# Feed-forward of a fused layer: three PSUM banks for its first matrix, a shorter sum of squares, and dequantised rows written at another place

## The chip, the cores and the metric

The kernel runs on all 8 cores of one Trainium2 chip. Every core runs the same program on two sequences of its own (2 x 2048 tokens of 1024 features); the cores exchange nothing. The metric is the device time of the slowest core in microseconds. The figures of single instructions come from one profiled execution of that core.

## The reference, cut to what matters

```python
x = x + attn(layernorm(x))            # local window attention and a latent branch, both gated
x = x + ffn(layernorm(x))

def qlora_linear(x, q, scale, bias, la, lb):
    w = (q / 7.5 - 1.0) * repeat(scale, 16, axis=1)
    return x @ w.T + bias + (x @ la.T) @ lb.T

def ffn(x):
    h = x
    for blk in range(3):
        y = qlora_linear(h, ...[2 * blk])        # first matrix, 1024 x 1024
        y = (y - mean(y)) * rsqrt(var(y) + 1e-5) * gamma + beta
        y = gelu(y)
        h = qlora_linear(y, ...[2 * blk + 1]) + h    # second matrix
    return h
```

The weights are 4-bit numbers stored as int8 with one scale for each group of 16; the product of the two low-rank matrices is added to the weight itself.

## The kernel before, in words

Each core goes through its 4096 tokens in NJ = 8 tiles of TT = 512. There are three stages, each a list of instructions written by hand for each engine, with semaphores between the engines: a latent branch, the attention with its output matrix, and the feed-forward. The change is in the last.

**The loop of the feed-forward.** A step s = 0..23 is one block of the three with one tile of tokens (`k3, tt = divmod(s, NJ)`). Features lie on the partitions. The first matrix is `y1(s, oc)`, eight groups of eight matmuls of 128x512 into one PSUM unit of 512 float32 columns (a bank). ScalarE evacuates each with `y1_evac` and a bias; its mean over the features has been taken out beforehand by centring the weight, so that the variance is the mean of the squares. VectorE squares the eight pieces (`square`), and `stats` sums them over the partitions by multiplying with a matrix of ones. ScalarE makes the reciprocal root of it (`rstd_b`), VectorE multiplies (`scale_y`), ScalarE applies gelu. The second matrix, `y2(s, oc)`, is evacuated by VectorE (`y2_evac`), which adds the residual.

**The order.** In iteration s TensorE runs `y1(s+1, 0..7)`, then `y2(s, 0)`, `y2(s, 1)`, `stats(s+1)`, then `y2(s, 2..7)` with two small low-rank products (`lora`) among them for s < 16. ScalarE runs the eight evacuations of y1(s+1), `rstd_b(s+1)`, the eight gelus of s+1 and, for s < 16, up to two `centre`. VectorE runs two `dequant_t`, the eight squares of s+1, four `y2_evac(s)`, a `dequant_w`, and then pairs of `scale_y(s+1)` between the other `y2_evac(s)`, with the second `dequant_w`. An engine runs its list in order: an instruction that waits holds all behind it.

**PSUM.** S0 and S1 have two banks each, O, D, J0 and J1 one each (lines 156 to 162). Before, y1 takes J0 and J1 in turn (`nextj`), y2 takes O and D, stats the first half of S0, lora S1. In the feed-forward the second half of S0 is not used. A unit counts its fillings and evacuations; `y1(s, oc)` waits until the former content of its unit is evacuated (`u.drained`).

**Weights of the next block.** While block k3 is computed, the 16 rows (128 x 1024) of weights of its second and then of the next block's first matrix are prepared: row n = 16 + 2s and 17 + 2s in iteration s. `DQ[n]` names matrix and row: n = 16 to 23 matrix 2, 24 to 31 matrix 3, 32 to 39 matrix 4, 40 to 47 matrix 5. Rows of even matrices are centred by ScalarE (`centre(n)`, line 674), which writes the weight; rows of odd ones are written by `dequant_w` directly. So ScalarE centres two rows at the end of iterations 0 to 3 and 8 to 11. The scales and the 4-bit numbers come in by POOL's queue (`load_dq`, lines 1110 and 1111) into one of two buffers, the one for even n and the other for odd n. The conditions of a load:

```python
prev = n - 1 if n <= 16 else n - 2
g.wait_ge(dq_w, prev + 1)
if DQ[prev][0] % 2 == 0:
    g.wait_ge(w_done, centred[prev + 1])
```

and its user, on VectorE (line 925):

```python
v.wait_ge(ld_q[par], 16 * dq_use(n))
v.wait_ge(ld_s[par], 16 * dq_use(n))
v.scalar_tensor_tensor(ss, qq, -7.5, ss, op0=ALU.add, op1=ALU.mult)
```

Lines that the rows name: 524 y1's matmuls, 532 stats, 549 and 554 y2 (554 and 557 in the last block, where tokens lie on the partitions and the residual is added by matmuls with an identity), 415 lora, 441 the attention's output matrix, 724 y1_evac, 740 gelu, 674 centre, 999 square, 820 a masking of 128x1024 in the first stage, 1025 and 1028 the addition of bias and residual in the last block.

Of the kernel before, what the change touches and what calls it, by code (L numbers as in the profile page):

```python
# [20 lines left out]
NJ = NTOK // TT  # L21
# [20 lines left out]
B_Y1, B_SQ = 16384, 24576  # L42
# [31 lines left out]
def build_program():  # L74
# [38 lines left out]
    with contextlib.ExitStack() as es:  # L113
# [12 lines left out]
        ONE = sbt("ONE", 128)  # L126
# [17 lines left out]
        a = lambda o, n: AR[:, o:o + n]  # L144
# [12 lines left out]
        unit = lambda name, o, n: Unit(ps[:, o:o + n], sem("f_" + name), sem("d_" + name))  # L157
        S0 = unit("S0", 0, 1024)
        S1 = unit("S1", 1024, 1024)
        UO = unit("O", 2048, 512)  # L160
        UD = unit("D", 2560, 512)
        J = [unit("J0", 3072, 512), unit("J1", 3584, 512)]
        jn = [0]

        def nextj():
            jn[0] += 1
            return J[jn[0] % 2]

        junit = {}
# [44 lines left out]
        sq_done = sem("sq_done")  # L214
# [8 lines left out]
        DQ = [(n % 2, n // 2) for n in range(16)]  # L223
# [30 lines left out]
        def pe(t):  # L254
# [24 lines left out]
            for j in range(NJ):  # L279
# [4 lines left out]
                for oc in range(4):  # L284
                    u = junit["gq", j, oc] = nextj()
                    k = u.take("gq", j, oc)
                    if k:
                        t.wait_ge(u.drained, k)
                    for c in range(8):
                        mm = t.matmul(u.ap, WB[:, c * 512 + oc * 128:c * 512 + oc * 128 + 128], xt(par, c),  # L290
                                      start=(c == 0), stop=(c == 7))
# [7 lines left out]
                k = UO.take("gk", j)  # L299
                if k:  # L300
                    t.wait_ge(UO.drained, k)
                for oc in range(4):
                    for c in range(8):
                        mm = t.matmul(UO.ap[:, oc * 128:oc * 128 + 128],
                                      WB[:, 4096 + c * 512 + oc * 128:4096 + c * 512 + oc * 128 + 128],
                                      a(L_XP + c * 128, 128), start=(c == 0), stop=(c == 7))
                mm.then_inc(UO.filled)
                k = UD.take("gv", j)
                if k:
                    t.wait_ge(UD.drained, k)  # L310
                for c in range(8):
                    mm = t.matmul(UD.ap, a(L_XP + c * 128, 128), a(L_WGV + c * 512, 512),
                                  start=(c == 0), stop=(c == 7))
                mm.then_inc(UD.filled)
                for oc in (2, 3):
                    u = junit["gq", j, oc]
                    t.wait_ge(u.drained, u.nth["gq", j, oc])
                t.wait_ge(UO.drained, UO.nth["gk", j])
                for u, cs in ((S0, (0, 1)), (S1, (2, 3))):
                    k = u.take("sl", j)  # L320
                    if k:
                        t.wait_ge(u.drained, k)
                    for c in cs:
                        mm = t.matmul(u.ap[:, (c % 2) * 512:(c % 2) * 512 + 512],
                                      a(L_GK + c * 128, 128), a(L_GQ + c * 512, 512), start=True, stop=True)
# [4 lines left out]
                k = UD.take("dl", j)  # L330
                t.wait_ge(UD.drained, k)
                for c in range(4):
                    mm = t.matmul(UD.ap, a(L_OH + c * 128, 128), a(L_E + c * 512, 512),
                                  start=(c == 0), stop=(c == 3))
                mm.then_inc(UD.filled)
                for u, cs in ((S0, (0, 1)), (S1, (2, 3))):
                    k = u.take("avl", j)
                    t.wait_ge(u.drained, k)
                    for c in cs:
                        mm = t.matmul(u.ap[:, (c % 2) * 512:(c % 2) * 512 + 512],  # L340
                                      a(L_GV + c * 128, 128), a(L_E + c * 512, 512), start=True, stop=True)
# [125 lines left out]
            k = UD.take("cb")  # L467
# [7 lines left out]
            for j in range(NJ):  # L475
                for n in range(8):
                    values(j, n)
                    if n == 3:
                        u = junit["z", j] = nextj()
                        k = u.take("z", j)  # L480
                        t.wait_ge(u.drained, k)
                        for c in range(8):
                            mm = t.matmul(u.ap, GZ[:, c * 128:c * 128 + 128], a(A_Q + c * 512, 512),
                                          start=(c == 0), stop=(c == 7))
# [3 lines left out]
                for p in range(8):  # L488
# [9 lines left out]
                    if p == 0:  # L498
                        for n in (6, 7):
                            u = junit["v", j, n]  # L500
# [12 lines left out]
            def y1(s, oc):  # L513
                k3, tt = divmod(s, NJ)
                if oc == 0:
                    if k3 == 0:
                        t.wait_ge(tr_r[tt], 64)
                    if tt == 0:
                        t.wait_ge(w_done, (8, 16, 24)[k3])
                u = junit["y1", s, oc] = nextj()  # L520
                k = u.take("y1", s, oc)
                t.wait_ge(u.drained, k)
                for c in range(8):
                    mm = t.matmul(u.ap, wmat(2 * k3, c, oc * 128, 128), rt(tt, c), start=(c == 0), stop=(c == 7))  # L524
                mm.then_inc(u.filled)

            def stats(s):
                t.wait_ge(sq_done, 8 * (s + 1))
                k = S0.take("st", s)
                t.wait_ge(S0.drained, k)  # L530
                for c in range(8):
                    mm = t.matmul(S0.ap[:, 0:512], ONE, a(B_SQ + c * 512, 512), start=(c == 0), stop=(c == 7))  # L532
                mm.then_inc(S0.filled)

            def y2(s, oc):
# [53 lines left out]
        def act(s):  # L589
# [81 lines left out]
            def centre(n):  # L671
                i, c = DQ[n]
                s.wait_ge(dq_w, n + 1)
                s.activation(wmat(i, c, 0, 1024), dq_buf(n)[0], AF.Identity,
                             bias=RSUM[:, 2 + centred[n] % 2:3 + centred[n] % 2]).then_inc(w_done)
# [9 lines left out]
            for j in range(NJ):  # L685
                for n in range(8):
                    u = junit["v", j, n]
# [4 lines left out]
                    if n == 3:  # L692
                        u = junit["z", j]
# [26 lines left out]
            def y1_evac(sn, oc):  # L720
                u = junit["y1", sn, oc]
                i = sn // NJ
                s.wait_ge(u.filled, u.nth["y1", sn, oc])
                s.activation(a(B_Y1 + (sn % 2) * 4096 + oc * 512, 512), u.ap, AF.Identity,  # L724
                             bias=CB[:, 8 * i + oc:8 * i + oc + 1]).then_inc(u.drained)
# [34 lines left out]
            for sn in range(3 * NJ):  # L760
                if sn + 1 < 3 * NJ:
                    for oc in range(8):
                        y1_evac(sn + 1, oc)
                    s.preload_act_table_set(LN_EXP)
                    rstd_b(sn + 1)
                    gelu(sn + 1)
                if sn < 2 * NJ:
                    for n in (16 + 2 * sn, 17 + 2 * sn):
                        if DQ[n][0] % 2 == 0:
                            centre(n)  # L770


        @block.vector
        def dve(v):
# [123 lines left out]
            def resid(j, p):  # L898
                sub, hf = divmod(p, 2)
                n = 4 * j + sub  # L900
                u = junit["wo", j, p]
                x = a(A_XR + (n % 2) * 1024 + hf * 512, 512)
                if hf == 0:
                    v.wait_ge(ld_xr[n % 2], 16 * (n // 2 + 1))
                v.wait_ge(u.filled, u.nth["wo", j, p])
                v.tensor_tensor(x, u.ap, x, op=ALU.add).then_inc(u.drained)  # L906
                v.drain()
                v.bn_stats(ST6[:, 6 * hf:6 * hf + 6], x)
                if hf == 1:
                    v.drain().then_inc(x2_done)  # L910
                    v.bn_aggr(MV2[:, 0:2], ST6[:, 0:12])
                    v.drain().then_inc(var2)

            def norm_a(n):
                v.wait_ge(rstd2, n + 1)
                if n >= 2:
                    v.wait_ge(st_xn2[n % 2], 16 * (n // 2))
                v.tensor_scalar(a(A_XN2 + (n % 2) * 1024, 1024), a(A_XR + (n % 2) * 1024, 1024),
                                MV2[:, 0:1], RST2[:, n % 2:n % 2 + 1], ALU.subtract, ALU.mult).then_inc(xn2_done)
# [7 lines left out]
            def dequant_w(n):  # L927
# [19 lines left out]
                else:  # L947
# [17 lines left out]
                            op=ALU.add).then_inc(UD.drained)  # L965
# [27 lines left out]
            def square(sn, c):  # L993
                u = junit["y1", sn, c]
                yb = a(B_Y1 + (sn % 2) * 4096 + c * 512, 512)
                v.wait_ge(u.drained, u.nth["y1", sn, c])
                if c == 0 and sn >= 1:
                    v.wait_ge(S0.filled, S0.nth["st", sn - 1])
                v.tensor_tensor(a(B_SQ + c * 512, 512), yb, yb, op=ALU.mult).then_inc(sq_done)  # L999

            def scale_y(sn, c):
                yb = a(B_Y1 + (sn % 2) * 4096 + c * 512, 512)
# [43 lines left out]
            v.drain()  # L1046
            for c in range(4):
                square(0, c)
            norm_a(n7 - 1)
            for c in range(4, 8):  # L1050
                square(0, c)
            resid(NJ - 1, 0)
            resid(NJ - 1, 1)
            norm_a(n7)
# [6 lines left out]
            for sn in range(3 * NJ):  # L1061
                if sn < 2 * NJ:
                    dequant_t(16 + 2 * sn)
                    dequant_t(17 + 2 * sn)
                if sn + 1 < 3 * NJ:
                    for c in range(8):
                        square(sn + 1, c)
                for oc in range(4):
                    y2_evac(sn, oc)
                if sn < 2 * NJ:  # L1070
                    dequant_w(16 + 2 * sn)
                for oc in range(4, 8):
                    if sn + 1 < 3 * NJ:
                        scale_y(sn + 1, 2 * oc - 8)
                        scale_y(sn + 1, 2 * oc - 7)
                    y2_evac(sn, oc)
                    if oc == 6 and sn < 2 * NJ:
                        dequant_w(17 + 2 * sn)
# [3 lines left out]
        def pool(g):  # L1082
# [10 lines left out]
            def load_dq(n):  # L1093
# [10 lines left out]
                if n == 17:  # L1104
                    g.wait_ge(mixed, 8 * NJ)
                    for u in J:
                        m = [k for k in u.nth if k[0] == "wo" and k[1] == NJ - 2]
# [270 lines left out]
```

## Time and profile before

| | |
|---|---|
| median of 3 runs | 1890.48 us (1888.58 to 1891.98) |
| the profiled execution | 1895.78 us, its span 1894.3 us |
| spans of the eight cores in it | 1878.3 to 1894.3 us, granted clock 0.958 to 0.964 |
| TensorE busy | 1606.5 us, 85% |
| VectorE busy | 1014.5 us, 54% |
| ScalarE busy | 837.0 us, 44% |
| POOL busy | 108.0 us, 6% |
| DMA | 162.55 MB, mean 86 GB/s |
| feed-forward from y1(1, 0) to the end | 1096.28 to 1894.3 us, 798 us |

The span runs from the first to the last instruction of the slowest core. PE is TensorE, PEld its weight loads, DVE VectorE, ACT ScalarE, SP the engine SyncE. A granted clock of 1.00 is TensorE at its 2.4 GHz level, 0.5 at 1.2 GHz. A release in brackets ("2.57 <-ACT AR L724") says how long the engine was idle before the row and which instruction ended that.

### The profile page before, as it was taken

How to read it: one execution, taken by the hardware profiler on the slowest of the kernel's cores; microseconds unless marked ns; L12 is line 12 of the kernel's file. 1: busy time of each engine (PE TensorE's matmuls, PEld its weight loads, DVE VectorE, ACT ScalarE, POOL GpSimd, SP SyncE). 2: the span in 40 equal slices, each digit the busy share in tenths (PEclk: the TensorE clock that was granted, in tenths of full speed). 3: DMA queues.
4: the chain of work that ended last, by engine and by line, in shares of the span. 5: the costliest groups of instructions: out<-in, count | busy, mean ns of one | idle time of the engine just before them, and what ended most of it. 6: DMA issues, size and time to landing. Idle time of an engine off the chain costs nothing.

```text
span 1894.3 us, 26192 instructions; the slowest of 8 cores (1878.3 to 1894.3 us)
## 1 busy us (share of the span) xinstructions
PE 1606.5 (85%) x8828; PEld 722.4 (38%) x8994; DVE 1014.5 (54%) x1473; ACT 837.0 (44%) x1224; POOL 108.0 (6%) x191
## 2 busy tenths in 40 slices
PE   0347689999998989889875878999999899999998
PEld 0123233444443434444332333334434344444444
DVE  1346575044464656474656754555545656565555
ACT  0123345466454535445452145454444544444442
POOL 2000200000000000000000000000010000000000
PEclk9878899999999999999998989999999999999999
DMA  9986754611223233231358381211121121032223
GB/s 150 157 130 135 144 142 156 130 41 51 54 69 79 69 78 100 58 89 43 81 93 185 88 155 36 48 41 44 28 62 29 28 56 42 15 111 90 100 101 123
DMA packets 134353, 162.55 MB, mean 86 GB/s; under 512 B 80608, under 2 KB 92304, under 8 KB 131024
## 3 DMA queue, kind: packets, MB, share of 16 engines
q1 hardware_dynamic: 100128, 97.02, 19.1%
q0 software_dynamic: 34096, 63.85, 18.9%
q8 instruction: 76, 1.25, 0.3%
q14 instruction: 53, 0.43, 0.1%
HBM read 123.91 MB, written 52.43 MB: 93 GB/s over the span
## 4 chain that ended last, share of the span: by engine, by line
PE 58%; DVE 15%; DVEq 6%; issue 6%; DMA 6%; SPq 5%; ACT 5%; ACTq 0%; POOL 0%; POOLq 0%
PE ps L524 14%; PE ps L349 10%; PE ps L451 6%; PE ps L549 6%; PE ps L554 4%; SPq L1192 4%; DMA XT<-AR 4%; PE ps L441 3%; DVE AR L1004 3%; PE ps L361 3%; DVEq L931 2%; PE ps L532 2%; PE ps L390 2%; PE ps L399 2%; DVE WA L809 2%
## 5 line engine op out<-in xcount | busy, mean ns | idle before, releaser
L524 PE MATMUL ps<-WA,WB 128*128 128x512 bf16 x1003 | 234.2, 389 | 27.2 <-ACT AR L724 21.8
L349 PE MATMUL ps<-XT,WA 128*128 128x512 bf16 x967 | 231.2, 381 | 7.8 <-issue 7.1
L656 ACT ACTIVATE AR<-ps 128x1024 bf16<-128x1024 f32 (+2 forms) x192 | 186.1, 970 | 99.9 <-PE ps L361 97.7
L740 ACT ACTIVATE AR<-AR,LNB,LNG 128x512 bf16<-128x512 bf16 x192 | 145.6, 806 | 154.0 <-DVE AR L1004 153.8
L724 ACT ACTIVATE AR<-ps,CB 128x512 bf16<-128x512 f32 x192 | 128.8, 683 | 181.3 <-PE ps L524 181.3
L290 PE MATMUL ps<-XT,WB 128*128 128x512 bf16 x254 | 69.0, 438 | 129.2 <-DMA XT<-AR 129.0
L524 PEld LDWEIGHTS ps<-WA,WB 128*128 128x128 bf16 x1024 | 101.0, 100 | 155.7 <-issue 45.4
L592 ACT ACTIVATE AR<-ps 128x512 bf16<-128x512 f32 x96 | 57.3, 597 | 207.3 <-PE ps L290 158.1
L863 DVE TENSOR_TENSOR AR<-AR,MLOC 128x3072 bf16<-128x3072 bf16 x48 | 84.4, 1759 | 109.9 <-ACT AR L656 109.9
L451 PE MATMUL ps<-WA,XT 128*128 128x512 bf16 x509 | 122.8, 400 | 23.6 <-DVE AR L906 23.5
L349 PEld LDWEIGHTS ps<-XT,WA 128*128 128x128 bf16 x1024 | 91.2, 98 | 121.5 <-issue 27.9
L441 PE MATMUL ps<-WA,AR 128*128 128x512 bf16 x503 | 123.2, 390 | 16.5 <-DVE AR L906 15.6
L1012 DVE SCALAR_TENSOR_TENSOR WA<-ps,BIAS,WA 128x512 bf16<-128x512 f32 x128 | 95.7, 748 | 76.3 <-PE ps L549 76.2
L554 PE MATMUL ps<-XT,AR 128*128 128x512 bf16 x498 | 121.6, 385 | 8.2 <-DVE AR L1028 4.0
L999 DVE TENSOR_TENSOR AR<-AR 128x512 bf16<-128x512 bf16 x192 | 73.5, 422 | 100.3 <-ACT AR L724 99.4
L925 DVE SCALAR_TENSOR_TENSOR AR<-AR 128x1024 f32<-128x1024 int8 x48 | 58.3, 1219 | 127.8 <-DMA AR<-scT 127.8
L1004 DVE TENSOR_TENSOR AR<-AR 128x512 bf16<-128x512 bf16 x192 | 123.5, 686 | 6.1 <-issue 6.1
L524 PE MATMUL ps<-WA,AR 128*128 128x512 bf16 x503 | 114.3, 383 | 13.1 <-ACT AR L724 12.6
L549 PE MATMUL ps<-AR,XT 128*128 128x512 bf16 x500 | 116.4, 379 | 4.1 <-DVE WA L1012 3.5
L549 PE MATMUL ps<-AR 128*128 128x512 bf16 x499 | 116.2, 379 | 4.1 <-DVE WA L1012 3.5
L893 DVE TENSOR_TENSOR AR<-ps,AR 128x512 bf16<-128x512 f32 x64 | 44.2, 690 | 115.9 <-PE ps L427 115.1
L290 PEld LDWEIGHTS ps<-XT,WB 128*128 128x128 bf16 x256 | 27.7, 110 | 170.1 <-issue 148.8
(134 smaller groups left out, 1988.6 us busy)
## 6 DMA issues: line engine op xcount, KB each, us to landing
AR<-scT POOLq DMA_DIRECT2D x48, 512.0 KB, 8.4
AR<-x_in POOLq DMA_DIRECT2D x64, 256.0 KB, 6.6
y<-AR SPq DMA_DIRECT2D x32, 512.0 KB, 2.9
xnT<-XT SPq DMA_DIRECT2D x8, 1024.0 KB, 3.9
remT<-AR SPq DMA_DIRECT2D x8, 1024.0 KB, 6.2
XT<-xnT SPq DMA_DIRECT2D x8, 1024.0 KB, 5.3
AR<-remT SPq DMA_DIRECT2D x64, 128.0 KB, 3.5
x<-AR SPq DMA_DIRECT2D x32, 256.0 KB, 2.8
```

The source lines that it names most:

```text
L290: mm = t.matmul(u.ap, WB[:, c * 512 + oc * 128:c * 512 + oc * 128 + 128], xt(par, c), start=(c == 0), stop=(c == 7))
L349: mm = t.matmul(u.ap, w(c, p * 128, 128), xt(j % 2, c), start=(c == 0), stop=(c == 7))
L441: mm = t.matmul(u.ap, a(A_MIX + (j % 2) * 4096 + c * 512 + sub * 128, 128), wo(c, hf * 512, 512), start=(c == 0), stop=(c == 7))
L451: mm = t.matmul(u.ap, xt(j % 2, c, tc * 128, 128), wv(c, hf * 512, 512), start=(c == 0), stop=(c == 7))
L524: mm = t.matmul(u.ap, wmat(2 * k3, c, oc * 128, 128), rt(tt, c), start=(c == 0), stop=(c == 7))
L549: mm = t.matmul(u.ap, wmat(2 * k3 + 1, c, oc * 128, 128), a(yb + c * 512, 512), start=(c == 0), stop=(c == 7))
L554: t.matmul(u.ap, a(yb + c * 512 + sub * 128, 128), wmat(5, c, hf * 512, 512), start=(c == 0), stop=False)
L656: s.activation(dst[:, :, col + lo:col + hi], src[:, :, lo:hi], AF.Exp, scale=ISQ).then_inc(u.drained)
L724: s.activation(a(B_Y1 + (sn % 2) * 4096 + oc * 512, 512), u.ap, AF.Identity, bias=CB[:, 8 * i + oc:8 * i + oc + 1]).then_inc(u.drained)
L740: s.activation(yb, yb, AF.Gelu, bias=LNB[:, 8 * i + c:8 * i + c + 1], scale=LNG[:, 8 * i + c:8 * i + c + 1]).then_inc(g_done)
L1004: v.tensor_tensor(yb, yb, f32v(B_RS, 512), op=ALU.mult).then_inc(yn_done)
L1012: v.scalar_tensor_tensor(rt(tt, oc), u.ap, BIAS[:, 8 * i1 + oc:8 * i1 + oc + 1], rt(tt, oc), op0=ALU.add, op1=ALU.add).then_inc(u.drained)
```

## The change

Four edits, all in the feed-forward.

1. y1 goes round three banks, J0, J1 and UX. UX is the second half of S0; its first use waits until S0 is evacuated.
2. VectorE adds the squares in halves: after squares 0 to 3 pieces 2 and 3 are added to 0 and 1, after squares 4 to 7 pieces 6 and 7 to 4 and 5, and then 4 and 5 to 0 and 1. Each addition is one instruction of 128x1024 behind a drain. `sq_done` is then raised once for a step, not eight times.
3. stats multiplies the two pieces that are left instead of eight.
4. ScalarE centres rows 14 + 2s and 15 + 2s (those of the iteration before) in iteration s behind y1_evac(s+1, 3) and y1_evac(s+1, 5), and no longer rows 16 + 2s and 17 + 2s behind the gelus of iteration s.

```diff
+        UX = unit("X", 512, 512)
@@ y1
-                u = junit["y1", s, oc] = nextj()
+                u = junit["y1", s, oc] = (J[0], J[1], UX)[(8 * s + oc) % 3]
                 k = u.take("y1", s, oc)
-                t.wait_ge(u.drained, k)
+                if k:
+                    t.wait_ge(u.drained, k)
+                else:
+                    t.wait_ge(S0.drained, S0.n)
@@ stats
-                t.wait_ge(sq_done, 8 * (s + 1))
+                t.wait_ge(sq_done, s + 1)
-                for c in range(8):
-                    mm = t.matmul(S0.ap[:, 0:512], ONE, a(B_SQ + c * 512, 512), start=(c == 0), stop=(c == 7))
+                for c in range(2):
+                    mm = t.matmul(S0.ap[:, 0:512], ONE, a(B_SQ + c * 512, 512), start=(c == 0), stop=(c == 1))
@@ ScalarE, loop over sn
                     for oc in range(8):
                         y1_evac(sn + 1, oc)
+                        if oc in (3, 5) and sn >= 1:
+                            n = 14 + 2 * sn + oc // 5
+                            if n < 48 and DQ[n][0] % 2 == 0:
+                                centre(n)
                     s.preload_act_table_set(LN_EXP)
                     rstd_b(sn + 1)
                     gelu(sn + 1)
-                if sn < 2 * NJ:
-                    for n in (16 + 2 * sn, 17 + 2 * sn):
-                        if DQ[n][0] % 2 == 0:
-                            centre(n)
@@ VectorE
-                v.tensor_tensor(a(B_SQ + c * 512, 512), yb, yb, op=ALU.mult).then_inc(sq_done)
+                v.tensor_tensor(a(B_SQ + c * 512, 512), yb, yb, op=ALU.mult)
+
+            def add_squares(o, n):
+
+                v.drain()
+                head = a(B_SQ + (o - n) * 512, n * 512)
+                return v.tensor_tensor(head, head, a(B_SQ + o * 512, n * 512), op=ALU.add)
@@ VectorE, before the loop
                 square(0, c)
+            add_squares(2, 2)
             norm_a(n7 - 1)
             for c in range(4, 8):
                 square(0, c)
+            add_squares(6, 2)
+            v.drain()
+            v.tensor_tensor(a(B_SQ, 1024), a(B_SQ, 1024), a(B_SQ + 2048, 1024), op=ALU.add).then_inc(sq_done)
@@ VectorE, loop over sn
                     for c in range(8):
                         square(sn + 1, c)
+                        if c in (3, 7):
+                            add_squares(c - 1, 2)
+                    v.drain()
+                    v.tensor_tensor(a(B_SQ, 1024), a(B_SQ, 1024), a(B_SQ + 2048, 1024), op=ALU.add).then_inc(sq_done)
```

## Rows read from the trace of the kernel before

**Rows 1.** The page: busy time, share of the span and instructions by engine

```profile
PE 1606.5 (85%) x8828; PEld 722.4 (38%) x8994; DVE 1014.5 (54%) x1473; ACT 837.0 (44%) x1224; POOL 108.0 (6%) x191
```

**Rows 2.** Windows: stretch and length, busy times, clock, DMA share, GB/s

```profile
1137.82:1279.02 141.20, 127.84 (x550) 54.01 (x561) 73.35 (x127) 69.20 (x88) 10.57 (x18) 0.96 0.20 42
1279.02:1374.32 95.30, 92.43 (x414) 39.64 (x421) 55.08 (x85) 45.69 (x60) 5.92 (x10) 1.00 0.14 35
...
1406.44:1544.36 137.92, 124.91 (x550) 53.24 (x560) 73.49 (x127) 69.20 (x88) 10.58 (x18) 0.99 0.18 42
...
1639.67:1868.01 228.34, 218.81 (x1152) 105.28 (x1175) 129.47 (x196) 106.21 (x140) 0.00 (x0) 1.00 0.27 92
```

**Rows 3.** Timeline of TensorE: start, length, line, count, idle before

```profile
1107.20 13.32 PE L524 MATMUL ps<-WA,WB 128*128 128x512 bf16 x47 [5.86 <-ACT AR L724]
1159.30 1.89 PE L532 MATMUL ps<-AR,ONE 128*128 128x512 bf16 x8
1243.60 3.62 PE L524 MATMUL ps<-WA,WB 128*128 128x512 bf16 x16
1249.79 12.02 PE L524 MATMUL ps<-WA,WB 128*128 128x512 bf16 x47 [2.57 <-ACT AR L724]
1283.06 10.52 PE L524 MATMUL ps<-WA,WB 128*128 128x512 bf16 x47 [0.42 <-ACT AR L724]
1041.55 3.40 PE L441 MATMUL ps<-WA,AR 128*128 128x512 bf16 x8 [9.73 <-DVE AR L906]
```

**Rows 4.** Timeline of ScalarE, ends of iterations 3 and 4

```profile
1246.90 2.17 ACT L674 ACTIVATE AR<-AR,RSUM 128x1024 bf16<-128x1024 f32 x2
1282.24 1.24 ACT L724 ACTIVATE AR<-ps,CB 128x512 bf16<-128x512 f32 x2
1285.04 0.69 ACT L724 ACTIVATE AR<-ps,CB 128x512 bf16<-128x512 f32 x1 [1.56 <-PE ps L524]
```

**Rows 5.** Waits of the whole span, then timeline of POOL's loads

```profile
DVE AR L925 <- DMA AR<-scT: 127.8, 23, 12.2
1143.02 0.56 POOL L1110 DMA_DIRECT2D AR<-qT  x1 [51.48 <-ACT AR L674]
1249.88 0.56 POOL L1110 DMA_DIRECT2D AR<-qT  x1
1280.43 0.56 POOL L1110 DMA_DIRECT2D AR<-qT  x1 [6.01 <-DVEq L950]
1577.55 0.56 POOL L1110 DMA_DIRECT2D AR<-qT  x1 [6.02 <-DVEq L950]
```

**Rows 6.** Timeline of VectorE: the uses of those loads and the squares

```profile
1153.10 2.36 DVE L925 SCALAR_TENSOR_TENSOR AR<-AR 128x1024 f32<-128x1024 int8 x2 [12.24 <-DMA AR<-scT]
1155.38 2.77 DVE L999 TENSOR_TENSOR AR<-AR 128x512 bf16<-128x512 bf16 x8
1259.63 1.23 DVE L925 SCALAR_TENSOR_TENSOR AR<-AR 128x1024 f32<-128x1024 int8 x1 [1.83 <-DMA AR<-scT]
1287.72 1.23 DVE L925 SCALAR_TENSOR_TENSOR AR<-AR 128x1024 f32<-128x1024 int8 x1 [4.60 <-DMA AR<-scT]
1387.31 1.23 DVE L925 SCALAR_TENSOR_TENSOR AR<-AR 128x1024 f32<-128x1024 int8 x1 [1.18 <-DMA AR<-scT]
1584.39 1.23 DVE L925 SCALAR_TENSOR_TENSOR AR<-AR 128x1024 f32<-128x1024 int8 x1 [4.13 <-DMA AR<-scT]
```

**Rows 7.** Groups of instructions by form: an operation on 128x1024 bf16

```profile
L820 DVE TENSOR_TENSOR AR<-AR 128x1024 bf16<-128x1024 bf16 x16 | 11.0, 692 | 10.1 <-ACT AR L632 10.1
```

**Rows 8.** Timeline of TensorE and VectorE in iteration 17

```profile
1688.65 1.89 PE L554 MATMUL ps<-XT,AR 128*128 128x512 bf16 x8
1701.01 1.67 PE L554 MATMUL ps<-XT,AR 128*128 128x512 bf16 x7 [0.72 <-DVE AR L1028]
1691.88 1.23 DVE L1025 TENSOR_TENSOR AR<-AR 128x1024 f32<-128x1024 bf16 x1 [0.27 <-issue]
```

**Rows 9.** Windows: granted clock (third figure from the end) after the 5.86 us wait

```profile
1107.20:1113.00 5.80, 5.80 (x14) 2.08 (x15) 1.28 (x3) 1.12 (x2) 0.00 (x0) 0.51 1.07 170
```

## The prediction

> **What bounds the kernel now.** I read the page first: TensorE is busy for 1606.5 of 1894.3 us, twice as long as ScalarE, and VectorE for 54% [rows 1]. Then the trace in stretches that begin where TensorE starts y1(s+1, 0) ("iteration s"): 35.3 us an iteration for s = 1 to 4, 34.5 for 9 to 12 (over both 34.89), 31.77 for s = 5 to 7 (three, and the three of s = 13 to 15 are like them), 32.62 for s = 16 to 22 [rows 2]. The kernel is bounded there by TensorE and by the few waits that interrupt it. TensorE's rows show them [rows 3]: in iteration 5, which starts at 1279.02 [rows 2], the third group of y1 starts 4.04 us after the first, where two groups take 3.46, so 0.59 us is lost to the evacuation by ScalarE; in iteration 4 it starts 6.19 us after the first, 2.73 us lost. The difference is on ScalarE [rows 4]: its last two gelus are followed in iteration 4 by two centrings of 1.13 us, and only then by y1_evac; in iteration 5 the evacuation follows the gelus at once.
>
> The other thing to see is what hangs on a centring. POOL starts the load of the next dequantised row about 0.6 us after the centring that frees its buffer, and VectorE, at the head of its next iteration, waits for that load (127.8 us in 23 waits over the span) [rows 5]. The loads of a pair issued together are used up to 10.1 us after POOL's start (1143.02 to 1153.10); a load issued alone 7.3 us after (1280.43 to 1287.72), and the shortest of the six alone 6.8 (1577.55 to 1584.39) [rows 5, 6]. The squares are queued behind both dequant_t on VectorE: in iteration 1 they end at 1158.15, and the statistics matmuls start at 1159.30 [rows 3, 6]. That path has 1.2 us to spare.
>
> **Part 1: statistics by two matmuls.** Six matmuls at 0.216 us go (8 take 1.73): -1.30 us in each iteration. VectorE adds three 128x1024 additions. The same form takes 0.69 us in the trace [rows 7]; with the 0.09 us that a drain leaves between dependent operations here this is 3 x 0.78 = 2.35 us after the squares (the first is partly beside the evacuations where squares wait for them). Where squares end with square 7 (0.43 after evacuation 7, which starts 1.98 us after its group's first matmul and takes 0.69), the sum is ready at 12.10 + 1.98 + 0.69 + 0.43 + 1.6 = 16.8 us after the iteration's start, and TensorE comes to the statistics at 13.82 + 3.46 = 17.3. Hidden by 0.5 us; without that cover it would cost 1.6 us.
>
> **Part 2: the third bank.** Bank 0 is free 3.9 us after the start (1282.93 in iteration 5), y1 now needs it at 5.19: the 0.59 us goes. Nothing in its place: later evacuations run at 0.69 against 1.73 us a group.
>
> So the six iterations without centring (5 to 7, 13 to 15) give 1.30 + 0.59 = 1.9 each, -11.3 in all. What is left there, the 0.58 us before y2(s, 6) for VectorE's evacuation, follows y2(s, 3) and does not move. In s = 16 to 22 y2 has 1.95 us a group [rows 8] and VectorE has 1.22 us of adding the bias before the first evacuation: 16.8 + 1.22 + 0.09 + 0.69 = 18.8, where y2(s, 2) could start at 13.82 + 3.9 + 0.43 = 18.15. A new wait of 0.6, and the second falls from 0.72 to about 0.5: 32.62 becomes 13.82 + 15.6 + 0.43 + 0.6 + 0.5 + 0.1 = 31.05, -1.6 each, -11.2.
>
> **Part 3: centring moved, and the loads behind it.** Centrings 16 to 23 and 32 to 39 go from the end of iteration s to the middle of y1 in iteration s+1 (1 to 4 and 9 to 12): behind evacuations 3 and 5. In the code load_dq(16+2s) waits for w_done of row 14+2s, POOL's next load stands behind it, and dequant_t(16+2s) and (17+2s) are the first things on VectorE in iteration s. Before, that centring was over at the iteration's start; now:
> - evacuation 5 starts at 8.64 + 1.98 = 10.6, ends 11.3; centring 1.13 -> 12.4; POOL starts the second load at 13.05.
> - The load has not been seen 3.4 us behind another. From below the lone one of 6.8, from above the pair's 10.1. I take 7.3, the lone one of iteration 5: a pair's second was used 9.75 us after its own start at 1249.88 with 1.3 us between the two, and 3.4 us apart it has 2.1 us less to queue. Used at 20.35.
> - dequant_t 1.23 -> 21.6; eight squares back to back 2.77 -> 24.4; three additions 2.35 -> 26.7. The first load (POOL at 9.6, used by 19.7 at the latest) is not the later one.
> - TensorE is ready at 17.3 and waits 9.5 us. What queues behind: y2(s, 2) to y2(s, 7), y1(s+2); and on VectorE y2_evac(s, 0), so the two banks of y2 stay full.
> - The clock: after a wait of 9.73 us eight matmuls took 3.2 instead of 1.73, and after 5.86 us the 48 of iteration 0 took 13.32 against 10.52 with no wait, granted clock 0.51 at first, i.e. the 1.2 GHz level [rows 3, 9]. I take that 2.8 us. Its bounds are 0 (a wait of 2.57 us cost 1.5 in iteration 4, 12.02 against 10.52, and the lower mean of s = 9 to 12 says that it is not paid each time) and 2.8.
>
> An iteration is then 13.82 + 3.46 + 9.5 + 0.43 + 2.8 + 10.37 (six groups of y2) + 1.07 (two lora) + 0.5 + 0.15 (small gaps, by iteration 5's own sum) = 42.1 us. VectorE's work behind the squares (8 x 0.75, 2 x 1.4, 8 x 0.65 = 14 us) ends about 3 us after TensorE's y2, as now, so the next y1 is not held. 42.1 - 34.89 = +7.2, eight times: +57.6. The loss is the wait and the clock; the 2.73 us of centring and the 1.9 of parts 1 and 2 are already in it.
>
> The Trainium skill, "DMA: Bandwidth & Descriptors", section "Anatomy of one DMA — SWDGE (gpsimd) path", gives 2.0 us plus bytes over 436 GB/s for a DMA that GpSimd issues; an estimate by it for the 640 KB of a row is 3.5 us, the wait would be 5.7 and the whole change about +1 us, no difference. The trace does not agree: no load of a row here is used under 6.8 us.
>
> **The rest.** Iteration 8 has no centring, but its loads start late, behind dequant_w(31): the second is used 13.0 us after the start (1387.31), squares end near 17.0 and the sum is ready at 19.4 instead of TensorE's 17.3. +2.1, clock +0.8 (half of what the 2.57 us wait cost), y1's wait -0.6 as in iteration 5, statistics -1.3: +1.0. Iteration 0: its y1(1, 2) is computed in the 5.86 us wait, -1.73, and -1.30: -3.0. Before it, the additions lie beside DMA-bound residual work: -0.5, bounds -2 and +2. The last iteration keeps its wait for all gelus; the shorter statistics before it give 1.3 less some 0.4 of the new wait: -0.9. SP's queue and the y stores have nothing moved in them.
>
> Sum: -0.5 - 3.0 + 57.6 - 11.3 + 1.0 - 11.2 - 0.9 = +31.7 us. Against the profiled 1895.8 us (span 1894.3) that is 1927.5; the profile stands 5.3 us over the median 1890.5, so the median would be 1922.2.
>
> **The rivals.**
> - *The load is in time (faster).* Its place is dequant_t in the eight iterations; with no stall they take 29.9 us, -5.0 each, -40 instead of +57.6, and the total is -66: 1824.6. It turns faster than before once wait and clock together cost under 8.3 us (29.9 + 8.3 = 38.2, +3.3 x 8 against the -25.9 of all else), i.e. with the clock's 2.8 the load is used under 3.3 us after POOL's start. For it: VectorE is idle for half an iteration. Against: 6.8 us is the shortest of all, and code order puts the squares behind the load. Chance 0.05.
> - *The later load is quick, about half the lone one (no difference).* By that mechanism the wait shrinks by 3.8 us in each of the eight: 1922.2 - 30.4 = 1891.8. The trace has no such load; 0.02. The Trainium skill's formula above is such a case.
> - *The clock stays up.* The wait costs 9.5 but not the 2.8: -22.4, 1899.8; with loads at 6.8 as well, 1896. Against it is the 9.73 us wait. 0.07.
> - *Loads as slow as in pairs, 10.1 us.* +2.8 x 8: 1944.6. For it: eight cores load at the same moments. 0.15.
> - *The third bank does nothing* (y1 waits as before, since VectorE's end and the gelus come later by as much): 0.59 x 21 = +12.4: 1934.6. 0.10.
>
> **How the numbers follow.** The forecast has 0.61. The range 1896 to 1945 leaves out the first rival and what lies beyond the third. A measurement here can tell about 0.2% (3.8 us). Faster 0.05, same 0.04, slower 0.91.
>
> **What would show it.** In the profile after: TensorE in iterations 1 to 4 and 9 to 12 idle 9 to 10 us just before the statistics (two matmuls), with the granted clock near 0.5 behind it, these iterations 41 to 43 us; POOL's second load 13 us after the iteration's start, VectorE idle before dequant_t twice, over 14 us in the first; iterations 5 to 7 and 13 to 15 at 29.9, 16 to 22 at 31.0. I am wrong if these eight iterations take under 38 us, or if the statistics do not wait.

## The result, and the profile after

The changed kernel takes 1936.5 us (median), the kernel before 1891.2 in the same session: ratio 1.0237, 95% interval 1.0211 to 1.0262. It is slower by 45 us. Of each kernel one more execution (1997.7 and 2102.2 us) was far longer, the latter with the clock of one half of the cores at 0.83 instead of 0.94, and the ratio leaves these two out. The forecast was 1922.2 in a range of 1896 to 1945, slower with a chance of 0.91. The profiled execution has 1935.85 us with a span of 1934.3, 40.0 more than the span of before.

The same stretches as in [rows 2], from one start of y1(s+1, 0) to another; the columns are stretch, length, busy times of PE, PEld, DVE, ACT and POOL, granted clock, DMA share, GB/s. Changed kernel:

```profile
1133.18:1305.55 172.37, 125.56 (x527) 52.13 (x537) 81.21 (x139) 69.17 (x88) 10.59 (x18) 0.86 0.16 34
1305.55:1396.21 90.66, 88.24 (x395) 37.89 (x402) 60.49 (x94) 45.67 (x60) 5.92 (x10) 1.00 0.16 39
1396.21:1431.06 34.85, 31.02 (x132) 12.97 (x134) 20.22 (x34) 15.22 (x20) 3.38 (x6) 0.95 0.24 46
1431.06:1599.35 168.29, 125.20 (x527) 52.20 (x536) 81.20 (x139) 69.29 (x88) 10.61 (x18) 0.87 0.16 36
1599.35:1689.01 89.66, 87.80 (x395) 38.04 (x402) 60.86 (x94) 45.67 (x60) 5.90 (x10) 1.00 0.15 38
1689.01:1908.02 219.01, 210.17 (x1112) 101.16 (x1133) 143.99 (x217) 106.26 (x140) 0.00 (x0) 1.00 0.29 96
```

Iterations 1 to 4 and 9 to 12 (first and fourth row) take 42.58 us each where they took 34.89; all the others are shorter, but for iteration 8 (third row). TensorE's busy time in the slow ones is less than before (125.6 against 127.8 us in four), their clock is lower (0.86 and 0.87 against 0.96 and 0.99): time without matmuls has been added. The chain of work that ended last names it. Changed kernel, iteration 1, which starts at 1133.18; start, length, what:

```profile
1143.80 0.04 ACT AR L729
1143.84 0.54 issue
1144.38 1.15 ACT AR L679
1145.57 0.50 issue
1146.07 0.57 POOL AR L1129
1146.66 8.39 DMA AR<-scT
1155.10 0.05 issue
1155.15 0.06 DVE AR L930
...
1159.90 0.69 DVE AR L1010
1160.62 0.04 issue
1160.66 0.70 DVE AR L1086
1161.37 0.24 issue
1161.61 1.01 PE ps L537 x2
1162.62 4.50 PE ps L554 x16
```

Read it downwards: evacuation 5 of y1 (L729), the centring behind it (L679), POOL's second load (L1129), 8.4 us of DMA, dequant_t (L930), the squares (in the rows left out), the additions (L1010, L1086), the statistics (L537), y2 (L554). This is the path of part 3, step by step. The same place on TensorE, with VectorE's waits for the loads in that iteration:

```profile
1133.18 13.98 PE L529 MATMUL ps<-WA,WB 128*128 128x512 bf16 x63
1146.99 3.62 PE L554 MATMUL ps<-AR,XT 128*128 128x512 bf16 x15
1161.61 1.01 PE L537 MATMUL ps<-AR,ONE 128*128 128x512 bf16 x2 [11.00 <-DVE AR L1086]
1162.42 4.68 PE L554 MATMUL ps<-AR,XT 128*128 128x512 bf16 x16
1151.73 1.22 DVE L930 SCALAR_TENSOR_TENSOR AR<-AR 128x1024 f32<-128x1024 int8 x1 [15.51 <-DMA AR<-scT]
1155.15 1.23 DVE L930 SCALAR_TENSOR_TENSOR AR<-AR 128x1024 f32<-128x1024 int8 x1 [2.20 <-DMA AR<-scT]
```

y1 now runs 13.8 us without a gap, where [rows 3] show a wait behind its second group. TensorE then stands for 11.0 us before the statistics. In the eight iterations this wait is 9.6 to 11.2 us, 10.5 on average. On the other seven cores of this execution it averages 9.6 to 10.1 us.

### The profile page after: what moved, and what is told of

Read it like the earlier page. It is cut to its first block, busy times and chain, and to the rows that moved or that the text cites. A ratio compares the mean times of both kernels' runs of the same rounds, so it can differ in the third digit from the quotient of the medians.

```text
span 1934.3 us, 26051 instructions; the slowest of 8 cores (1916.3 to 1934.3 us)
## 1 busy us (share of the span) xinstructions
PE 1582.4 (82%) x8687; PEld 709.5 (37%) x8850; DVE 1061.2 (55%) x1545; ACT 837.0 (43%) x1224; POOL 108.0 (6%) x191
## 4 chain that ended last, share of the span: by engine, by line
PE 55%; DVE 14%; DMA 11%; DVEq 6%; issue 6%; SPq 4%; ACT 4%; POOL 1%; ACTq 0%; POOLq 0%
PE ps L529 14%; PE ps L351 10%; PE ps L554 7%; PE ps L453 6%; DMA AR<-scT 4%; SPq L1211 4%; DMA XT<-AR 4%; PE ps L559 3%; PE ps L443 3%; PE ps L363 2%; PE ps L392 2%; DVEq L936 2%; ACT AR L661 2%; PE ps L401 2%; PE ps L276 1%
## 5 line engine op out<-in xcount | busy, mean ns | idle before, releaser
L529 PE MATMUL ps<-WA,WB 128*128 128x512 bf16 x1003 | 224.6, 381 | 10.3 <-ACT AR L729 5.9
L729 ACT ACTIVATE AR<-ps,CB 128x512 bf16<-128x512 f32 x192 | 128.8, 682 | 140.8 <-PE ps L529 140.7
L930 DVE SCALAR_TENSOR_TENSOR AR<-AR 128x1024 f32<-128x1024 int8 x48 | 58.4, 1218 | 178.7 <-DMA AR<-scT 178.6
L554 PE MATMUL ps<-AR 128*128 128x512 bf16 x499 | 122.6, 397 | 5.5 <-DVE WA L1023 4.4
L554 PE MATMUL ps<-AR,XT 128*128 128x512 bf16 x501 | 122.3, 393 | 4.4 <-DVE WA L1023 3.6
```

The costliest lines, as they stand in the source:

```text
L554: mm = t.matmul(u.ap, wmat(2 * k3 + 1, c, oc * 128, 128), a(yb + c * 512, 512), start=(c == 0), stop=(c == 7))
```

## The experiments

Iteration lengths below are means over iterations 1 to 4 and 9 to 12 ("the eight") and over 5 to 7 and 13 to 15 ("the six"), from the starts of y1 on TensorE in each profile. Times are given as ratios to runs of the kernel before on the same chip.

| kernel | ratio, 95% interval | the eight, us | the six | iteration 8 | s = 16 to 21 |
|---|---|---|---|---|---|
| before | 1 | 34.89 | 31.77 | 32.12 | 32.6 |
| changed | 1.0237 (1.0211 to 1.0262) | 42.58 | 30.05 | 34.85 | 31.3 |
| changed, second chip | 1.0187 (1.0152 to 1.0223) | 41.86 | 29.94 | 37.28 | 31.3 |
| changed, centring back | 0.9982 (0.9957 to 1.0006) | 37.33 | 29.94 | 39.65 | 31.3 |
| before, centring moved | 1.0288 (1.0262 to 1.0313) | 41.19 | 31.76 | 32.56 | 32.6 |
| before, third bank | 0.9903 (0.9875 to 0.9931) | 34.31 | 31.18 | 37.30 | 31.8 |
| before, pair sums | 0.9955 (0.9920 to 0.9989) | 35.22 | 30.52 | 35.31 | 32.1 |
| changed, wait filled | 1.0132 (1.0058 to 1.0205) | 40.01 | 29.94 | 35.76 | 31.3 |
| changed, centring earlier | no interval | 39.09 | 29.94 | 39.68 | 31.3 |
| changed, four buffers | 0.9694 (0.9649 to 0.9739) | 29.99 | 29.94 | 37.91 | 31.3 |
| before, four buffers | 0.9987 (0.9961 to 1.0013) | 34.59 | 31.77 | 33.72 | 32.6 |
| four buffers, no pair sums | 0.9793 (0.9734 to 0.9852) | 31.24 | 31.19 | 38.76 | 31.8 |

The four columns on the right are the slowest core of one execution each. Over all eight cores of the same executions the eight average 34.4 us before, 41.9 changed (41.7 on the second chip), 36.8 with the centring back, 41.4 with only the centring moved, 34.0 and 35.2 with only the bank and only the sums, 40.0 with the wait filled, 38.6 with the centring earlier. Iteration 8 differs from core to core within one execution, 32.1 to 36.6 us before and 31.6 to 39.5 changed, so its column says little about a kernel. The kernel before takes 1900.7 us (median) on the chip of the first four experiments, not 1891.2, so the times expected there are read as differences to it.

The theory (A): the moved centring starts the loads late, and everything behind them waits. The rival (B): the additions on VectorE or the third bank cost, and the place of the centring is innocent.

**Centring put back in the changed kernel**

```diff
-                        if oc in (3, 5) and sn >= 1:
-                            n = 14 + 2 * sn + oc // 5
-                            if n < 48 and DQ[n][0] % 2 == 0:
-                                centre(n)
...
                     gelu(sn + 1)
+                if sn < 2 * NJ:
+                    for n in (16 + 2 * sn, 17 + 2 * sn):
+                        if DQ[n][0] % 2 == 0:
+                            centre(n)
```

> The changed kernel with one part undone: the rows are centred again behind the gelus, at the end of the iteration. Third bank and pair additions stay. Theory A (the load chain): the changed kernel is slow because in the eight iterations 1 to 4 and 9 to 12 the loads start 7 us later. POOL's second load then starts again about 6 us after the iteration's start, is used at 15 to 16, and the third addition ends 6.2 us after that, at about 22; the statistics wait 3 to 4 us instead of 9.6 to 11.2, these iterations take about 36 us instead of 42.6, and the time is about 1884 us (1878 to 1892). The other iterations stay as in the changed kernel. Theory B (the centring is innocent, the additions or the third bank cost): about 1936 us, unchanged.

The ratio falls from 1.02 to 0.998: with this one part undone the whole loss is gone. B is out. The time is 1896.3 us (median), 0.2% under the kernel before, where 7 us less had been expected. The eight take 37.3 us, not 36, still 2.4 more than before (35.4 to 37.7 on the eight cores). TensorE, POOL and VectorE of that kernel in iteration 1, start 1136.64:

```profile
1142.83 8.79 PE L529 MATMUL ps<-WA,WB 128*128 128x512 bf16 x40 [0.84 <-ACT AR L729]
1158.84 1.01 PE L537 MATMUL ps<-AR,ONE 128*128 128x512 bf16 x2 [3.76 <-DVE AR L1086]
1143.00 0.58 POOL L1129 DMA_DIRECT2D AR<-qT  x1
1152.38 1.23 DVE L930 SCALAR_TENSOR_TENSOR AR<-AR 128x1024 f32<-128x1024 int8 x1 [1.67 <-DMA AR<-scT]
```

The second load starts at 6.4 us and is used at 15.7; 6.5 us later the statistics start, with a wait of 3.8 us. Even at the old place the load bounds the iteration as soon as TensorE comes earlier and the additions stand behind it.

**Only the centring moved**

The same move of the centring, made in the kernel before.

> The kernel before with only the centring moved; two banks, eight statistics matmuls, no additions. Theory A: the whole loss comes with this part. The second load starts at about 13.5 us, is used at about 22, the squares end at 26, TensorE waits about 8 us there, the eight iterations take about 41.5 us instead of 34.9: +50 to +55 us, 1943 us (1932 to 1950), slower than the changed kernel itself since its two gains are missing. Theory B (the move only hurts because the additions are queued behind the squares): at most +15 us, 1905 us.

Ratio 1.029, the eight at 41.2 us: the move alone makes the whole loss and more, with eight statistics matmuls and without an addition. TensorE waits there 7.1 to 8.0 us. Iteration 1 (start 1145.53) on POOL, VectorE and TensorE:

```profile
1159.08 0.56 POOL L1110 DMA_DIRECT2D AR<-qT  x1 [2.05 <-ACT AR L674]
1166.75 1.23 DVE L925 SCALAR_TENSOR_TENSOR AR<-AR 128x1024 f32<-128x1024 int8 x1 [1.84 <-DMA AR<-scT]
1170.90 3.44 PE L532 MATMUL ps<-AR,ONE 128*128 128x512 bf16 x8 [7.29 <-DVE AR L999]
```

That is +55 us on this chip, of the +50 to +55 expected; the wait was a little shorter than the 8 us expected, since the second load was used 7.7 us after its start and not 8.6.

**Only the third bank, only the pair sums**

The line that chooses the bank (its declaration and its first wait go with it):

```diff
-                u = junit["y1", s, oc] = nextj()
+                u = junit["y1", s, oc] = (J[0], J[1], UX)[(8 * s + oc) % 3]
```

> The kernel before with only the third bank. Theory A: 0.59 us in each of the six iterations 5 to 7 and 13 to 15, 0.8 us in each of 16 to 22, 1.7 in iteration 0, and in the eight iterations with centring at most 1 us each, since there the squares wait for the load anyway: -12 to -19 us, about 1874 us. Rival: the wait of 2.6 us in the eight iterations goes entirely with its clock, -3 us each: about 1856 us.

> The kernel before with only the pair additions and the short statistics (two banks, centring at its old place). Theory A: -1.3 us in the six iterations 5 to 7 and 13 to 15, -0.5 in 16 to 22, but in the eight with centring the sum is ready 2.3 us later than TensorE, which costs 1 to 2 us net in each, and iteration 8 loses 2: together about 0, 1892 us (1886 to 1898). Rival: the additions are hidden everywhere, -1.3 us in 23 iterations: 1861 us.

The bank is worth 1.0%, the sums 0.45% (9 us, a little more than the "about 0" that was expected). In the six both come as counted: 31.18 is 0.59 below 31.77, and 30.52 is 1.25 below. In the eight the bank gives only 0.6 us (the statistics wait for the squares: 0.57 to 3.65 us), and the sums cost 0.3; over all eight cores it is 0.4 and 0.8. Both fit A. The span of the profiled execution with the bank is only 8 us under that of before, where the ratio says 18: it was the longest of its four, with an iteration 8 of 37.3 us on its slowest core and 31.3 to 34.7 on the others. The bank's row in the middle, iteration 4 (start 1244.5), shows what takes the place of the 2.57 us wait:

```profile
1250.67 8.79 PE L529 MATMUL ps<-WA,WB 128*128 128x512 bf16 x40 [0.85 <-ACT AR L729]
1264.58 1.89 PE L537 MATMUL ps<-AR,ONE 128*128 128x512 bf16 x8 [1.67 <-DVE AR L1004]
```

**The centrings earlier by two groups of y1**

```diff
-                        if oc in (3, 5) and sn >= 1:
-                            n = 14 + 2 * sn + oc // 5
+                        if oc in (1, 3) and sn >= 1:
+                            n = 14 + 2 * sn + oc // 3
```

> The changed kernel with the two centrings one group of two earlier, behind evacuations 1 and 3 instead of 3 and 5. Theory A: the second load starts at 9.5 instead of 12.9 us, everything behind it comes 3.4 us earlier, one for one: 39.2 instead of 42.6 us an iteration, -27 us against the changed kernel. Rival: the loads are bound by what the DMA moves at that time and not by their start, or VectorE holds: less than -10 us.

This gives the size of the effect for a smaller delay. The second load starts at 9.45 us instead of 12.9, as planned, and the eight take 39.1 us against 41.9 on the same chip: -2.8 for 3.45. Where the two are alike it is one for one and more (iterations 9 to 12: 37.9 against 41.6), where the load took 9.2 to 9.7 us instead of 7.6 to 8.1 it is less (1 to 4: 40.3 against 42.1). Over all eight cores it is -3.1 for 3.45. The whole time of this kernel gave no interval (its two shortest executions have 1912.2 and 1919.0 us, the changed kernel 1935.3 to 1937.7, so 17 to 24 less, where 27 had been expected), so this rests on the iterations.

**The wait filled with matmuls**

```diff
-                t.wait_ge(sq_done, s + 1)
                 k = S0.take("st", s)
                 t.wait_ge(S0.drained, k)
+                if s - 1 in (1, 2, 3, 4, 9, 10, 11, 12):
+                    for c in range(44):
+                        t.matmul(S0.ap[:, 0:512], ONE, MLOC[:, 0:512], start=True, stop=True)
+                t.wait_ge(sq_done, s + 1)
```

> The changed kernel, with 44 matmuls of no use (ones times a constant, 9.5 us at 0.216 us each) that TensorE runs into the still free statistics bank in the eight iterations while it waits for the squares. The wait itself stays. Theory: what the clock costs behind the wait is 2.0 us an iteration (in the profile of the changed kernel the statistics take 1.0 instead of 0.6 us and the next 16 matmuls of y2 5.15 on average instead of 3.62): -16 us against the changed kernel. By the prediction's 2.8 us: -22 us. Rival: behind the wait VectorE is the bound and the slow clock is hidden: 0.

Iteration 1 of this kernel, start 1151.71, its iterations 1 to 4, and below them those of the changed kernel on the same chip:

```profile
1168.98 9.66 PE L537 MATMUL ps<-MLOC,ONE 128*128 128x512 bf16 x44
1178.75 0.59 PE L540 MATMUL ps<-AR,ONE 128*128 128x512 bf16 x2
1179.41 3.61 PE L557 MATMUL ps<-AR,XT 128*128 128x512 bf16 x16
1151.71:1311.59 159.88, 157.26 (x713) 67.45 (x712) 81.26 (x139) 69.18 (x88) 10.59 (x18) 1.00 0.16 38
...
1136.75:1305.19 168.44, 127.47 (x537) 52.51 (x536) 81.21 (x139) 69.19 (x88) 10.59 (x18) 0.87 0.16 36
```

The statistics start 27.0 us after the iteration's start, as without the filling (27.1), but then take 0.59 instead of 1.01 us and the 16 matmuls of y2 3.6 instead of 4.7 and more; the clock of the four iterations is 1.00 instead of 0.87. The eight take 40.01 instead of 41.86 us: the clock costs 1.86 us an iteration (1.7 over all eight cores), 15 us in all. The prediction had 2.8. The whole time moved less clearly (medians 1929.3 and 1936.1). The slowest core of this profile reached y1(2, 0) at 1151.7 us, that of the other at 1136.8: its granted clock in the first 400 us was 0.82, where all cores of the other execution had 0.90 to 0.92. That part has nothing to do with the filling.

**Four buffers for the rows, so that a load does not hang on the last centring**

```diff
+B_DQS2, B_DQS3, B_DQQ2, B_DQQ3 = 30720, 32768, 44032, 44544
...
+            if n >= 18 and n % 4 >= 2:
+                o, q = ((B_DQS2, B_DQQ2), (B_DQS3, B_DQQ3))[n % 2]
+                return f32v(o, 1024), a(q, 512).bitcast(I8), 2 + n % 2
...
                     g.wait_ge(dq_w, prev + 1)
-                    if DQ[prev][0] % 2 == 0:
-                        g.wait_ge(w_done, centred[prev + 1])
+                    back = prev if n <= 17 else n - 4
+                    if DQ[back][0] % 2 == 0 and back >= 0:
+                        g.wait_ge(w_done, centred[back + 1])
```

> The changed kernel with four instead of two buffers for the rows that are dequantised: a load waits for the dequantisation of two rows before (as now) and for the centring of four rows before, not of two. The centrings stay at their new place. Theory A: the loads no longer hang on the centring, the eight iterations look like 5 to 7, 30 us instead of 42.6: -100 us against the changed kernel, about 0.972 of the kernel before (1850 us where that takes 1900). If instead the centring's work on ScalarE or the additions cost by themselves, the eight iterations stay over 33 us.

> The kernel before with the four buffers alone. Theory A: there the squares come just in time, so little is gained: the 2.7 us wait for the centring on ScalarE stays, 34.9 becomes 34 to 34.9 an iteration, 0 to -7 us. Rival: the late load is the bound of these iterations already: -3 us in each of the eight, -24 us.

> The four-buffer version without the pair additions: eight statistics matmuls, third bank, centring at its new place. The additions are then worth what they save TensorE with no load in the way: 1.3 us in 16 iterations and 0.5 in 7, so this one is 24 us slower than the four-buffer version with them. Rival: the additions are worth nothing, as in the whole change: no difference.

This takes away what made the load wait and leaves all else of the change. The ratio is 0.969, 3.1% faster than before and 5% faster than the change: the version to keep. Its stretches for iterations 1 to 4 and 5 to 7, and iteration 2 (start 1162.96) on TensorE, POOL and VectorE:

```profile
1133.00:1252.77 119.77, 117.98 (x537) 50.80 (x536) 82.00 (x139) 69.19 (x88) 9.43 (x16) 1.00 0.18 50
1252.77:1342.76 89.99, 88.65 (x403) 38.00 (x402) 60.68 (x94) 45.69 (x60) 5.93 (x10) 1.00 0.14 37
...
1162.96 13.98 PE L535 MATMUL ps<-WA,WB 128*128 128x512 bf16 x64
1180.23 0.59 PE L543 MATMUL ps<-AR,ONE 128*128 128x512 bf16 x2
1164.72 0.56 POOL L1136 DMA_DIRECT2D AR<-qT  x1 [5.64 <-DVE RSUM L950]
1172.12 1.23 DVE L936 SCALAR_TENSOR_TENSOR AR<-AR 128x1024 f32<-128x1024 int8 x1 [4.99 <-DMA AR<-scT]
1179.09 0.69 DVE L1092 TENSOR_TENSOR AR<-AR 128x1024 bf16<-128x1024 bf16 x1
```

POOL starts the second load 1.8 us after the iteration's start, released by VectorE and no longer by ScalarE's centring; it is used at 9.2, the last addition ends at 16.8, and the statistics start at 17.3 without a wait. These iterations are now 30 us, like the six. The kernel before gains nothing from the buffers (0.9987, no difference): there the squares were mostly in time. And the sums are worth 19 us in the four-buffer kernel (1858.0 against 1838.6 without and with them), 1.25 us in each of the first 15 iterations but the eighth and 0.55 in the later ones; 24 had been expected.

**What is left in iteration 8.** It takes 37.9 us in the four-buffer version (start 1342.76):

```profile
1344.17 1.01 POOL L1200 DMA_DIRECT2D LALB<-lalb  x2 [29.02 <-DVEq L961]
1346.34 0.58 POOL L1136 DMA_DIRECT2D AR<-qT  x1
1358.22 2.36 DVE L936 SCALAR_TENSOR_TENSOR AR<-AR 128x1024 f32<-128x1024 int8 x2 [12.49 <-DMA AR<-scT]
1365.82 1.01 PE L543 MATMUL ps<-AR,ONE 128*128 128x512 bf16 x2 [5.62 <-DVE AR L1092]
```

The loads of two rows and two small ones (the low-rank matrices) stand on POOL's queue behind dequant_w(31), and the rows are used over 13 us after their start. This is the slowest core; on the other seven the iteration takes 31.8 to 36.2 us. In the four-buffer kernel without the sums it takes 31.26 us on seven cores, where the second row is used 12.4 to 13.0 us after the iteration's start, and 38.76 on the slowest, where it is used at 17.8. So the length follows the landing of these loads, and the slowest core is in part the one on which they were late. Why they are late on one core and not on another the runs do not say. Issuing the two row loads ahead of the low-rank matrices might take them out of that wait; 7 us on this core is an estimate from the difference between 37.9 and its neighbours' 30.0, and no run has a time of that version.

## Why the prediction was right, point by point

| step | predicted, us | in the two profiles |
|---|---|---|
| start and iteration 0 | -0.5 - 3.0 | -4.6 (y1(2, 0) at 1133.18 instead of 1137.82) |
| the eight | +57.6 (42.1 an iteration) | +61.5 (42.58) |
| the six | -11.3 | -10.3 |
| iteration 8 | +1.0 | +2.7 |
| s = 16 to 22 | -11.2 | -9.3 |
| end | -0.9 | 0.0 |
| sum | +31.7 | +40.0 |

**The mechanism** was the one forecast and is shown: taking the moved centring back removes the loss, moving it alone makes it, shifting it by 3.45 us changes the iteration by 2.8 (3.1 over all cores), and giving the loads buffers of their own makes it vanish.

**The sizes within the eight.** POOL's second load started at 12.9 us (13.05 predicted). The mis-sized term is the load: 7.3 us were taken from the lone load of iteration 5, and from its start to its use it was 7.6 to 9.3 us in the eight, 8.6 on average; the first load, started 3.2 us before it, was still under way. On the other cores of this execution the average is 7.6 to 8.2 us, and 7.7 on the slowest core of the second chip. The prediction had this number in hand: its own figures, a use 9.75 us after the start and 2.1 us less to queue, give 7.65 and not 7.3. From dequant_t to the statistics 6.46 us passed (6.35 predicted). The wait was 10.5 us, not 9.5, and the statistics started 28.0 us after the iteration's start instead of 26.8. Against this the clock was sized too high: 1.86 by the filled wait, where the prediction took 2.8 from one place. The same place, y1 in iteration 0, lost 1.7 to 2.8 us in the kernels of the other runs, behind waits of 4.2 to 7.3 us. What stands behind the start of the statistics took 14.6 us instead of 15.3. The two errors, +1.2 and -0.7, leave the 0.5 us between 42.6 and 42.1; that they nearly cancel is luck. The rival of slow loads (10.1 us) was about half right for iterations 1 to 4 of this core, where the load took 9.0 to 9.3 us.

The Trainium skill ("DMA: Bandwidth & Descriptors", section "Anatomy of one DMA — SWDGE (gpsimd) path") is cited in the prediction for an estimate of 3.5 us for such a load. The traces do not agree: no load of a row in the feed-forward of these kernels is used under 6.5 us.

**The third bank and the sums** came as worked out where no load is in the way: 29.9 us in iterations 13 to 15, 30.1 to 30.4 in 5 to 7 (in iteration 6 with a 0.4 us wait for the squares), y1 without a gap. For s = 16 to 22 the new wait for y2's first evacuation was there (0.57 to 0.65 us, 0.6 predicted), and the second is 0.5, yet 31.3 us stand for 31.05. Changed kernel, iteration 17, and below it the same group in iteration 18 of the kernel before:

```profile
1745.09 1.89 PE L559 MATMUL ps<-XT,AR 128*128 128x512 bf16 x8
1746.82 0.39 PE L562 MATMUL ps<-IDN,WA 128*128 128x128 bf16 x4
1747.71 1.89 PE L559 MATMUL ps<-XT,AR 128*128 128x512 bf16 x8 [0.50 <-DVE AR L1039]
...
1733.43 1.89 PE L554 MATMUL ps<-XT,AR 128*128 128x512 bf16 x8 [0.50 <-DVE AR L1028]
```

A group of 1.95 us with a wait of 0.50 in brackets takes 2.62, so each of the two waits costs 0.17 us more than its bracket, which the sum left out. And the second wait did not fall: it was 0.50 before too. The 0.72 of [rows 8] stands in front of a row with seven of eight matmuls, and the one whose record is missing is the other 0.22.

**Iteration 8** cannot be judged by one core: +2.7 us on this one, where the sum was ready 20.3 us after the start, not 19.4, and TensorE waited 2.9 us instead of 2.1. Averaged over the eight cores the iteration takes 34.5 us in the changed kernel and 32.8 in the kernel before, +1.7. **The end** did not shorten, since the prediction counted it twice: the shorter statistics before the last iteration belong to s = 22, which the row above already holds (32.6 and 31.3 us). From the last iteration's start to the end it is 26.3 us in both, with a wait for the gelus of 3.6 and 3.7.

**The rest of the 45 us.** The two spans differ by 40.0. The profile of before lay 4.6 us over the median of its runs, that of after at its median (1935.9 and 1936.5), and the prediction carried the offset of before into the forecast. On the second chip the ratio is 1.0187. So the forecast of 31.7 fell short by 8 us of the traces' difference, the rest is the spread between executions.

**The rivals.** The load in time: no, VectorE waited 178.6 us for loads in the whole span where it had waited 127.8 [rows 5]. The later load is quick: no, it took 8.6 us. The clock stays up: no, 0.86 against 0.96, and 1.86 us lost. The third bank does nothing: no, alone it is worth 1.0%.

**What the prediction did not ask** is what the other two parts would be worth if the centring had stayed. It read 1.2 us to spare on the path of the load from iteration 1; in iteration 2 the statistics of the kernel before already waited 0.49 us for a square. With the centring put back TensorE reaches the statistics 3 us earlier than in the kernel before (iteration 1: 18.4 us after the start against 21.5) and the additions lengthen the other path, so it waits 3.6 to 4.7 us there, and that kernel shows no difference that can be measured.

## What to carry to other kernels

Before moving an operation away from a busy place, look for who waits on its semaphore: here a 1.1 us write also released a buffer, and the load behind it, for which an engine waits at the head of its list, takes about 8 us, so that nearly all of the delay came back (3.1 of 3.45 us in the run that shifted it). If the release is what ties the two, give the load another buffer; the whole change is then worth 3%. How much of that the move of the centring brings was not measured by itself. And where several parts of a change shorten one path, see what the next path has to spare: two good parts (1.0% and 0.45% alone) gave nothing that could be measured together until the load was out of the way.

## What the runs showed of the hardware

A load of a row (a 128 KB and a 512 KB transfer on POOL's queue) is used 6.8 to 8.6 us after its start when it is alone (slowest cores, iterations 5 to 7 and 13 to 15 of the two-buffer kernels), 7.1 to 9.7 when it starts 3.1 to 3.5 us behind another, up to 11.6 when two start 1.1 to 1.5 us apart, and up to 14.5 in iteration 8. The same load at the same place differs between cores and executions. Matmuls that only keep TensorE busy during a wait of 10 us kept the granted clock at 1.00, the 2.4 GHz level, and saved 1.86 us behind it (1.7 over all cores). The y1 of iteration 0 lost 1.7 to 2.8 us to the clock in all these kernels, behind waits of 4.2 to 7.3 us. And the start of y1(2, 0) on the slowest core varied from 1133 to 1146 us over eleven executions of nearly the same program, and was 1152 in the twelfth with a clock of 0.82 at its beginning. That is more than most of the effects sought here: the iterations in the trace were the sharper measure, best over all eight cores.
